# Layer 0 of a two-layer cross-attention kernel in 64x64 blocks, with the MLP in two groups and new orders on four engines

### Which function is being tuned?

```python
# layer 0, for each of 16 batches of 64 channels by 256 positions (C=64, D=256)
x_q = einsum('oc,bcn->bno', w_qk, y);  x_k = einsum('oc,bcn->bon', w_qk, x)
x_v = einsum('oc,bcn->bon', w_v, x) + b_v
attention = softmax(einsum('bnc,bcm->bnm', x_q, x_k), axis=-1)
attention = attention / (1e-07 + attention.sum(axis=1, keepdims=True))
x_r = einsum('bcn,bnm->bcm', x_v, attention)
x = x + relu(einsum('oc,bcn->bon', w_t, x - x_r) + b_t)
# layer 1: 64 queries and 64 keys of width 256 a batch, 16 heads, inner width 1024
q = layer_norm(x, ln1) @ q_w + q_b;  k = y @ k_w + k_b;  v = y @ v_w + v_b
hidden = softmax(q @ k.T / sqrt(16) + mask) @ v @ cproj_w + cproj_b + x   # by heads
return hidden + gelu(layer_norm(hidden, ln2) @ fc_w + fc_b) @ proj_w + proj_b
```

### Which lines change?

- make_u: eight 64x64 matmuls a pair, each on the half of the rows of one batch, in place of two 128x128 ones on a block-diagonal operand. evict_u reads them in two instructions, one a batch, from two PSUM banks.
- energy: eight 64x64 matmuls a pair in place of four 64x128 ones.
- quad(n): u and energy of pair n-1, w_t x of pair n-2 and gram x of pair n stand in one run.
- make_queries: by quarters of the tokens (eight times 256 wide, not four times 512), and its eviction too.
- MLP: two groups of four pairs, so 16 blocks of 512 columns in place of 8 of 512 and 16 of 256. split_ff falls into two calls, split_high and split_low, and colsum_inv into colsum_ln and colsum_inv.
- PSUM banks come from tables by pair. Pair 1 of both inputs is loaded by itself, by the scalar engine's queue.
- The orders of all four engines are rewritten.

```diff
@@ -180,7 +178,7 @@
 
             return t[2 * a:2 * b].rearrange("(n e) c m -> (e c) n m", e=2)
 
-        LOADS = [(0, 1), (1, NH), (NH, N)]
+        LOADS = [(0, 1), (1, 2), (2, NH), (NH, N)]
 
         def landed(eng, sems, n):
 
...
         HEAD_HALVES = [slice(0, H // 2), slice(H // 2, H)]
-        scores_ps = psum[:, 0:J, 0:G * P]
-        probsT_ps = psum[:, PROBST:PROBST + 2, :].rearrange("p a (b t) -> p (a b) t", t=P)
-
-
-
-        GROUPS = [(0, 4, 0), (4, 2, 0), (6, 2, 2)]
-        CTX_BANK, KEYS_BANK = [6, 7, 5, 6], [7, 7, 6, 5]
-        VALUES_BANK, QUERIES_BANK = [4, 7, 7, 5], [4, 7, 6, 4]
-        FC_BANK = [7, 6, 2, 4, 1, 3, 0, 2, 4, 0, 3, 1, 2, 4, 0, 3, 3, 2, 4, 2, 3, 0, 1, 3]
-        PROJECT_BANK = [5, 4, 5, 7, 0, 4, 5, 0]
+        def scores_ps(n):
+            return psum[:, SCORES_BANK[n]:SCORES_BANK[n] + J, 0:G * P]
+
+
+
+
+        WTX_LAG = 2
+        GROUPS = [(0, 4, 0), (4, 4, 0)]
+        GX_BANK, WTX_BANK, MIX_BANK = [0, 0, 5, 7, 1, 6, 1, 1], [6, 2, 3, 4, 2, 2, 6, 7], [4, 1, 0, 5, 0, 7, 4, 7]
+        U_BANK = [(0, 3), (5, 6), (7, 2), (1, 3), (6, 4), (1, 2), (1, 2), (0, 6)]
+        ENERGY_BANK = [(1, 2), (7, 0), (3, 0), (5, 6), (1, 3), (3, 4), (3, 5), (3, 5)]
+        CTX_BANK, KEYS_BANK = [4, 1, 7, 0], [0, 7, 6, 4]
+        VALUES_BANK, QUERIES_BANK = [0, 3, 5, 4], [7, 2, 5, 6, 5, 6, 6, 4]
+        TURN_BANK, SCORES_BANK, VEC_BANK = [2, 7, 5, 1, 5, 5, 7, 7], [4, 0, 0, 0, 0, 0, 0, 0], 4
+        PROBST_BANK = [(5, 4), (7, 4), (7, 6), (4, 5), (4, 5), (7, 4), (4, 6), (6, 4)]
+        HEADS_BANK, ATTN_BANK, HIDDEN_BANK = [4, 5, 6, 5, 5, 4, 7, 7], [7, 5, 6, 5, 7, 4, 6, 5], [6, 7, 4, 6, 5, 4, 7, 4]
+        FC_BANK = [6, 7, 4, 7, 5, 5, 6, 4, 4, 5, 4, 5, 4, 5, 4, 5]
+        PROJECT_BANK = [6, 4, 7, 5, 4, 5, 4, 5]
 
         def group_of(n):
             return next((k, g) for k, g in enumerate(GROUPS) if g[0] <= n < g[0] + g[1])
...
+            load_swapped(sp, 2)
             load_weight(sp, "k_w", wk, "k")
             load_weight(sp, "v_w", wv, "v")
-            load_swapped(sp, 2)
-            load_pairs(sp, "x", rows, x_loaded, 2)
+            load_swapped(sp, 3)
+            load_pairs(sp, "x", rows, x_loaded, 3)
             for name, at in (("ln1_w", LN1_W), ("ln1_b", LN1_B), ("q_b", Q_B), ("k_b", K_B), ("v_b", V_B),
                              ("ln2_w", LN2_W), ("ln2_b", LN2_B), ("fc_b", FC_B)):
                 load_vec(sp, 1, name, at, vec_loaded)
...
             def evict_gx(n):
-                wait(dve, "gx_made" if n == 0 else "u_made", n + 1)
-                dve.tensor_copy(gx[:, n % 2, :], halfbank(PROJ0, 0)).then_inc(S["gx_ready"], 1)
+                wait(dve, "gx_made", n + 1)
+                dve.tensor_copy(gx[:, n % 2, :], halfbank(GX_BANK[n], 0)).then_inc(S["gx_ready"], 1)
 
             def evict_u(n):
-                wait(dve, "u_made", n + 1)
+                if n + 1 < N:
+                    wait(dve, "gx_made", n + 2)
+                wait(dve, "wtx_made", n + 2 - WTX_LAG)
                 wait(dve, "scaled_u", 4 * (n - 1))
                 if n == 0:
                     dve.wait_ge(wtbv_ready, 1)
                     dve.wait_ge(zeros_ready, 2)
-                dst = uext[:, n % 2, :, :].rearrange("p j (b c) -> p j b c", b=3)[:, :, 0:3:2, :]
-                dve.tensor_tensor(dst, halfbank(PROJ0, 1).rearrange("p (j b c) -> p j b c", j=2, b=2),
-                                  wtbv[:].rearrange("p (j b c) -> p j b c", j=1, b=1)
-                                  .broadcast_to([P, 2, 2, C]), ALU.add).then_inc(S["u_ready"], 1)
+                for e in range(2):
+                    ins = dve.tensor_tensor(uext[:, n % 2, :, 2 * e * C:(2 * e + 1) * C],
+                                            psum[:, U_BANK[n][e], D:D + 2 * C].rearrange("p (j c) -> p j c", j=2),
+                                            wtbv[:].unsqueeze(1).broadcast_to([P, 2, C]), ALU.add)
+                ins.then_inc(S["u_ready"], 1)
 
             def energy_max(n, e):
...
 
-            def split_ff(k):
+            def split_at(k):
                 m, (first, count, at) = k % M, GROUPS[k // M]
-                cols, src = slice(at * P, (at + count) * P), act_ff[:, k % 2, 0:count * P]
+                return m, slice(at * P, (at + count) * P), act_ff[:, k % 2, 0:count * P]
+
+            def split_high(k):
+                m, cols, src = split_at(k)
                 wait(dve, "gelu_ready", k + 1)
-
                 if m == 0:
                     wait(dve, "mlp_made", pairs_before(k // M))
                 dve.tensor_copy(ff[0][:, m, cols], src).then_inc(S["ff_hi"], 1)
+
+            def split_low(k):
+                m, cols, src = split_at(k)
                 wait(dve, "ff_hi", k + 1)
                 dve.tensor_tensor(ff[1][:, m, cols], src, ff[0][:, m, cols].bitcast(F32),
                                   ALU.subtract).then_inc(S["ff_lo"], 1)
...
-            hidden(5); high_part(6); scores_shifted(7, 1); inverse_of_sum(6, 1); sum_of_probs(7, 0)
-            hidden_mean_var(5); split_ff(0); split_ff(1); inverse_of_sum(7, 0); high_part(7); sum_of_probs(7, 1)
-            split_ff(2); inverse_of_sum(7, 1); split_ff(3); split_ff(4); split_ff(5); hidden(6)
-            hidden_mean_var(6); split_ff(6); split_ff(7); hidden(7); hidden_mean_var(7); result(0); result(1)
-            split_ff(8); split_ff(9); split_ff(10); split_ff(11); result(2); split_ff(12); split_ff(13)
-            split_ff(14); split_ff(15); split_ff(16); result(3); split_ff(17); split_ff(18); result(4)
-            split_ff(19); split_ff(20); split_ff(21); split_ff(22); split_ff(23); result(5); result(6)
...
+            split_high(8); split_low(8); split_high(9); split_low(9); split_high(10); split_low(10)
+            split_high(11); split_low(11); split_high(12); split_low(12); split_high(13); split_low(13)
+            split_high(14); split_low(14); split_high(15); split_low(15); result(4); result(5); result(6)
             result(7)
 
...
 
             def make_u(n):
                 if n == 0:
-                    pe.wait_ge(wtv_ready, 2)
+                    pe.wait_ge(wtv_ready, 1)
+                landed(pe, x_loaded, n)
                 for j in range(2):
-                    ins = mm(psum[:, PROJ0, D + j * P:D + (j + 1) * P], rows[:, n, j * P:(j + 1) * P], wtvT[:])
+                    for c in range(2):
+                        for e in range(2):
+                            r = rows_of(e)
+                            at = D + j * C
+                            ins = mm(psum[rows_of(c), U_BANK[n][e], at:at + C],
+                                     rows[r, n, j * P + c * C:j * P + (c + 1) * C], wtvT[r, :])
                 ins.then_inc(S["u_made"], 1)
-
-            def proj(n):
-                make_gx(n)
-                make_u(n)
-
-            def proj_and_wtx(n, k):
-                wtx(k)
-                make_gx(n)
-                make_u(n)
 
             def energy(n):
                 wait(pe, "gx_ready", n + 1)
                 landed(pe, y_loaded, n)
                 for j in range(2):
-                    for e in range(2):
-                        r = rows_of(1 - e)
-                        ins = mm(halfbank(ENERGY + e, j), ys[r, n, j * P:(j + 1) * P], gx[r, n % 2, :])
-                        if j == 1:
-                            ins.then_inc(S["energy_made"], 1)
+                    for c in range(2):
+                        for e in range(2):
+                            r = rows_of(1 - e)
+                            ins = mm(psum[rows_of(c), ENERGY_BANK[n][e], j * D:(j + 1) * D],
+                                     ys[r, n, j * P + c * C:j * P + (c + 1) * C], gx[r, n % 2, :])
+                            if j == c == 1:
+                                ins.then_inc(S["energy_made"], 1)
+
+            def quad(n):
+                make_u(n - 1)
+                if n > 1:
+                    energy(n - 1)
+                wait(pe, "u_made", n)
+                if n >= WTX_LAG:
+                    wtx(n - WTX_LAG)
+                if n < N:
+                    make_gx(n)
 
             def mix(n):
                 wait(pe, "scaled_u", 4 * (n + 1))
...
 
-            def make_queries(h, g):
+            def make_queries(q, g):
                 pe.wait_ge(w_loaded["q"], 16)
-                wait(pe, "x1t_ready", 2 * NH * (h + 1))
+                wait(pe, "x1t_ready", G * 2 * (q + 1))
+                tok = slice(2 * q % NH * P, (2 * q % NH + 2) * P)
                 for c in range(G):
-                    ins = mm(bank(QUERIES_BANK[2 * h + g]), wq[:, c, g * P:(g + 1) * P], x1T[:, c, :], c == 0, c == G - 1)
+                    ins = mm(halfbank(QUERIES_BANK[2 * q + g], 0), wq[:, c, g * P:(g + 1) * P], x1T[:, c, tok],
+                             c == 0, c == G - 1)
                 ins.then_inc(S["queries_made"], 1)
 
             def scores(n):
-                wait(pe, "queries_ready", G * (n // NH + 1))
+                wait(pe, "queries_ready", G * (n // 2 + 1))
```

(70 more changed lines are left out.)

258 lines of the change are left out of this document (112 added, 146 removed).

### Where does the old version spend its time?

The page is one execution under the profiler, slowest core; times in us unless marked ns, Lnnn a source line. Parts: engine busy times, 40 slices in busy tenths (PEclk is TensorE's granted clock), DMA queues, the critical chain, the costliest instruction groups (busy, mean ns, idle before and its releaser), DMA issues.

```text
span 147.6 us, 3966 instructions
## 1 busy us (share of the span) xinstructions
PE 139.1 (94%) x1464; PEld 106.2 (72%) x1464; DVE 111.7 (76%) x262; ACT 96.2 (65%) x236; POOL 85.1 (58%) x143
## 2 busy tenths in 40 slices
PE   7999999999999999989998899999679999999992
PEld 7666556656653785765666678787569999999992
DVE  2386789989786799999999889759995386866511
ACT  3953575758969689969899898895665027334100
POOL 7026467998886762872688988985935244600000
PEclk9999999999999999999999999999999999999999
DMA  3899700020003000022000000200000021011021
GB/s 83 230 251 269 251 4 0 4 75 2 0 12 104 30 0 0 4 73 75 0 4 2 4 4 0 71 4 0 0 0 4 0 73 36 4 36 36 0 68 43
DMA packets 6630, 6.87 MB, mean 47 GB/s; under 512 B 894, under 2 KB 6036, under 8 KB 6612
## 3 DMA queue, kind: packets, MB, share of 16 engines
q1 hardware_dynamic: 6148, 6.10, 14.8%
q0 software_dynamic: 160, 0.26, 0.7%
q10 hardware_dynamic: 304, 0.26, 0.6%
HBM read 5.57 MB, written 1.05 MB: 45 GB/s over the span
## 4 chain that ended last, share of the span: by engine, by line
PE 62%; DVE 9%; POOL 8%; ACT 7%; issue 6%; DMA 4%; SPq 2%; DVEq 0%; ACTq 0%
PE psum L786 57%; DMA ys<-in_ctx_dram 4%; POOL hidT_lo L377 2%; DVE ff_lo L734 2%; ACT hidf L405 2%; POOL probs L367 2%; PE psum L884 2%; DVE ff_hi L732 2%; PE psum L946 1%; SPq L235 1%; PE psum L892 1%; POOL wpj_lo L331 1%; POOL rows L372 1%; ACT hidT_hi L513 1%; DVE xn L662 1%
## 5 line engine op out<-in xcount | busy, mean ns | idle before, releaser
L520 ACT ACTIVATE ys<-psum,vec 128x256 f32<-128x256 f32 (+1 forms) x24 | 12.9, 546 | 17.1 <-DVE ff_lo L734 9.9
L367 POOL TENSOR_TENSOR probs<-probs,pinv 128x512 f32<-128x512 f32 x16 | 17.4, 1093 | 11.2 <-DVE pinv L692 11.1
L456 ACT ACTIVATE att<-psum,nmax 128x256 f32<-128x256 f32 x32 | 14.8, 476 | 8.9 <-DVE nmax L631 8.9
L786 PE MATMUL psum<-wpj_hi,ff_hi 128*128 128x256 f32 x64 | 18.2, 285 | 0.1
L339 POOL TENSOR_SCALAR us<-uext,rinv 128x128 f32<-128x128 f32 x32 | 13.1, 422 | 8.9 <-DVE rinv L636 8.5
L786 PE MATMUL psum<-wpj_lo,ff_hi 128*128 128x256 f32 x64 | 17.8, 278 | 0.0
L786 PE MATMUL psum<-wpj_hi,ff_lo 128*128 128x256 f32 x64 | 17.8, 278 | 0.0
L786 PE MATMUL psum<-hidT_hi,wfc_hi 128*128 128x256 f32 (+1 forms) x48 | 15.9, 332 | 0.8 <-POOL hidT_lo L377 0.8
L732 DVE CAST ff_hi<-ys 128x256 fp32r<-128x256 f32 (+1 forms) x24 | 12.4, 516 | 4.3 <-ACT ys L520 4.3
L734 DVE TENSOR_TENSOR ff_lo<-ys,ff_hi 128x256 fp32r<-128x256 f32 (+1 forms) x24 | 15.0, 625 | 0.8
L786 PE MATMUL psum<-att,us 128*64 128x256 f32 x128 | 15.6, 385 | 0.0
(11 more groups left out here) (124 smaller groups left out, 381.4 us busy)
## 6 DMA issues: line engine op xcount, KB each, us to landing
wstage<-in_L_xattn_fc_w_dram SPq DMA_DIRECT2D x4, 256.0 KB, 4.6
wstage<-in_L_xattn_proj_w_dram SPq DMA_DIRECT2D x4, 256.0 KB, 2.8
out_dram<-rows SPq DMA_DIRECT2D x8, 128.0 KB, 1.7
ys<-in_ctx_dram SPq DMA_DIRECT2D x2, 256.0 KB, 6.6
rows<-in_x_dram SPq DMA_DIRECT2D x1, 512.0 KB, 7.9
rows<-in_x_dram SPq DMA_DIRECT2D x1, 384.0 KB, 3.4
ys<-in_ctx_dram SPq DMA_DIRECT2D x2, 192.0 KB, 4.6
wk<-in_L_xattn_k_w_dram SPq DMA_DIRECT2D x1, 256.0 KB, 5.4
```

The source lines that it names most:

```text
L367: pool.tensor_tensor(half, half, pinv[:, n % 2, HEAD_HALVES[i]].unsqueeze(2).broadcast_to([P, H // 2, C]), ALU.mult).then_inc(S["probs_rea ...
L456: act.activation(att[:, n % 2, e, j, :], halfbank(ENERGY + e, j), ACT.Exp, bias=nmax[:, n % 2, e, j:j + 1], accum_out=rsum[:, n % 2, e, j: ...
L520: act.activation(act_ff[:, k % 2, 0:width], psum[:, FC_BANK[k], 0:width], ACT.Gelu_apprx_tanh, bias=col(FC_B + k % M)).then_inc(S["gelu_re ...
L786: return pe.matmul(dst, lhsT, rhs, start=start, stop=stop)
```

### How fast was the old version?

| | |
|---|---|
| time, median of 3 runs (lowest to highest) | 149.43 us (149.15 to 149.47) |
| profiled execution: its own time, its span | 149.71 us, 147.6 us |
| TensorE (PE) busy | 139.1 us, 94% |
| VectorE (DVE) busy | 111.7 us, 76% |
| ScalarE (ACT) busy | 96.2 us, 65% |
| GpSimd (POOL) busy | 85.1 us, 58% |
| granted TensorE clock | 1.00 over the whole span |

### What was expected?

The prediction took TensorE to bound the kernel, busy 10.00 of 10 us from 20 to 60 us. Its terms, -3.5 (layer 0) + 1.9 (MLP stall) - 1.5 (idle) = -3.1 us, gave 146.3 us, 80% range 143.5 to 149.6.

### What happened to the run time?

The kernel now needs 3.6% more time.

The changed kernel takes 154.78 us (median of 4, 153.41 to 155.67), the kernel before 149.45: a ratio of 1.036, 95% interval 1.025 to 1.047. It is slower by some 5 us. Measured again on another chip it took 153.73 us against 149.61, a ratio of 1.030 (1.023 to 1.038), some 4 us. The executions of the kernel before fall into two groups about 3 us apart (149.15 to 149.47 and 152.64 here), so the experiments are compared by their faster executions too. The profiled execution took 155.67 us, its span is 153.6 us (before: 147.6).

A forecast was written before the change was run, and what follows sets the result against it.

The forecast's parts named there:

- a stall in the MLP: Second MLP group: VectorE splits a block in 1.68 us, slower than TensorE's 1.4, so TensorE stalls, costing 1.9 us.
- less idle time: TensorE's old idle from 60 to 90 and 100 to 110 us (2.2 and 2.1 us) shrinks by perhaps 1.5 us.
- The size of the saving: Layer 0, u, energy, w_t x and gram x on TensorE: 0.4 to 0.5 us a pair, 3.5 us for eight.
- That it lies on the path: Layer 0, 20 to 60 us: what the change takes from TensorE shortens the kernel, as long as VectorE follows; 3.5 us.
- The sentence on the slower side: VectorE, 9.1 to 9.8 of 10 from 60 to 90 us, turns the gain into waits, stall stays: 151 us; slower 0.18.
- The clock: Rival from the experiments: changed kernel lost time because TensorE ran at half pace until 17.5 us, against 6.2 before; no chance given.

The follow-up runs named there:

- repetition: The changed kernel measured once more with no edit, for another trace: 153.73 us (153.50 to 155.24), its profiled execution 155.24 us.
- late weight splits: Changed kernel with ten more dummy matmuls and mask_rows() moved back, plus MLP weight splits 4 to 7 moved behind the last scores_shifted: 156.07 us.

### Why was the prediction wrong?

**The forecast.** It said 146.3 us, faster, against 149.4 before; measured are 154.8 and, on another chip, 153.7. It rested on TensorE being full (10.00 us busy of 10) from 20 to 60 us, so that work taken from it in layer 0 would shorten the kernel, 3.5 us, and on two smaller terms, +1.9 us for a stall in the MLP and -1.5 us for less idle time.

**The size of the saving was right.** u, the energies, w_t x and gram x of a pair take 1.68 us in place of 2.29, so 0.6 us a pair where 0.4 to 0.5 was forecast.

**That it lies on the path was wrong, and this is the step that failed.** The forecast took 3.5 us saved on TensorE as 3.5 us off the kernel, on the condition that VectorE follows. In the changed kernel with ten more dummy matmuls at the start, u and the energies were given back operands of 128 columns: TensorE was busy 1.8 us more and the kernel took 0.4 us more (154.00 and 153.59). So this work of TensorE in layer 0 does not set the time of the changed kernel. What stands in its place are waits. Between 10 and 60 us TensorE idles 6.0 us against 0.1 (measured with the mask conversion moved back, see below), and 4.7 us of this ended with an instruction of VectorE. Whether TensorE alone held the old kernel there was not tested.

The sentence on the slower side, that VectorE's load turns the gain into waits, at 151 us, named this mechanism, though it put VectorE's limit at 60 to 90 us and the waits came before 60. The new orders put more on VectorE between 10 and 60 us, 45.0 busy of 50 us against 41.8: all eight splits of the MLP weights (5.0 us) where five were (2.1 us), and two evictions of u a pair where one was. With four of the eight moved behind the softmax, and GpSimd's four with them, the scores of pair 7 began 1.7 us earlier. Some of the busy time is stretched, as where VectorE's normalisation of layer 1's input (xn) and GpSimd's weight split run together in the first profile of the changed kernel:

```profile
32.39 1.39 POOL L337 TENSOR_TENSOR wfc_lo<-wstage,wfc_hi 128x512 fp32r<-128x512 f32 x1
32.58 1.35 DVE L671 TENSOR_SCALAR xn<-rows,x_mv,x_rstd_t 128x256 f32<-128x256 f32 x1
```

It takes 1.35 us where its median is 0.49, and TensorE waited 1.3 us for it. The Trainium skill ("SBUF — State Buffer", who interferes with whom) calls this an exclusive lock on a port pair that the two engines share; the trace is in line with it, since VectorE's instruction ends only 0.15 us after GpSimd's. But removing this one wait moved nothing at the end.

**The main cause: before the last scores TensorE waits longer than it saves.** The start of the scores of pair 7, the last of the softmax, divides each trace:

| us | kernel before | changed, mask moved back | changed, as it is (repetition) |
|---|---|---|---|
| TensorE busy up to the scores of pair 7 | 83.7 | 80.3 | 81.4 |
| TensorE idle up to them | 3.7 | 9.8 | 11.5 |
| scores of pair 7 start | 87.37 | 90.03 | 92.91 |
| from there to the end of the span | 60.2 | 60.3 | 60.3 |

Against the kernel before, the one with the mask moved back has 3.5 us less work and 6.1 us more waiting up to there, which make the 2.7 us by which the second span is longer than the first (150.3 and 147.6). The two kernels with ten more dummies at the start say the same: 3.1 us less work, 5.0 us more waiting, spans of 151.5 and 149.6.

*The attention mask's conversion, moved ahead of pair 1 of layer 0, adds 1.3 us and in some executions more.* VectorE works its list in order and stood 3.40 us before this call until the load landed at 17.55 us. Moving the call back brought the fastest execution from 153.41 to 152.14 us and the profiled one from 155.24 to 152.39. Of these 2.9 us about 1.5 (an estimate from the durations) are a fall of TensorE's clock to half, behind the 3.51 us in which it had stood idle for the mask. The medians (153.73 and 153.34, on different chips) spread too far to confirm the gain. The same call moved early in the old kernel, where VectorE then waited 2.28 us, made its fastest execution 1.3 us slower. With the ten dummies, where the wait was only 0.20 us, moving it gained nothing. The forecast looked at durations and at no landing time.

*What stays, some 3 us, are the other waits of layer 0.* TensorE waited 0.4 to 1.4 us for each of six results (the low part of the keys' input, u, xn, the mix, the exponentials, and GpSimd's scaled u). Only the wait for xn was tried, by another order of TensorE's calls, and it came back in two other places. The orders, the PSUM banks, the order of the loads and the width of the blocks changed together, and no run has one of them alone. Which of them makes the waits stays open.

**The MLP stall did not come, and the regrouping shows no net cost.** Forecast were 1.68 us a block for VectorE's splits and 1.9 us of stall. The second group took 1.12 us a block, less than the 1.4 us of TensorE: the 763 and 917 ns of the old trace were read where GpSimd worked beside, and where it did not, the same two instructions took 0.41 and 0.69 us in the old trace too. Counted from project(0), the first output block of the MLP, the rest of the changed kernel is 1.7 us longer (37.6 and 35.9 us), but that is work of TensorE that the old order had done ahead of this point. From the scores of pair 7 to the end, all traces but two take 60.2 or 60.3 us, with the old groups or the new; the exceptions are 60.0 with the 128-wide operands and 63.1 with the late weight splits. TensorE has 55.1 and 55.4 us of work there. VectorE has 31.9 us left in the changed kernel and 39.8 in the old one, so a cost of the regrouping may be hidden by work that was done earlier; no run changed the groups alone. The idle time between 60 and 110 us, expected to shrink by 1.5 us, stayed: 4.4 us before, 4.6 after.

**The clock was a rival and is not the main cause.** In the profile of the changed kernel matmuls ran at half pace until 17.0 us, 11 us longer than in the profile before. Yet the execution that had them at full pace from 4.4 us took 155.24 us against 155.67, held by the mask and then by the fall of the clock behind it, and with the mask moved back and an early clock the kernel still took 152.39. Part of the spread between executions of one kernel (149 to 153 us for the kernel before) may be the clock's; no trace of a 153 us execution shows it.

### What carries over to other kernels?

A full engine is not a bound by itself: if a second one stands at 85 to 90% in the same stretch, ask how much it would need to be if the first were faster, before a saving is counted. When an order is rewritten, hold every call that needs a load against the time that load lands, for one early call on an in-order engine stops everything behind it. To find where two orders part, count from a point behind which the engine that is followed has the same left to do: from project(0) the MLP looked 1.7 us dearer, from the last scores both kernels needed the same time and all of the loss lay before them.

### What did the runs show of the hardware that was not expected?

TensorE's pace at the start differs between executions of one program: in the changed kernel the same 16 energy matmuls took 1.99 us in one and 1.09 us in another, while the granted clock was shown as 1.00 in both. It stayed at half pace until 17.0 us although TensorE was busy 8.95 of the first 10 us and nearly all of the next 7. It also falls again in the middle of a kernel: behind 3.51 us in which TensorE stood idle the granted clock was 0.50 from 22 to 24 us, and sixteen matmuls took 2.48 us in place of 1.95.

With 64x64 blocks, sixteen matmuls of energies need 0.86 us from start to next start where eight of 64x128 need 1.06 us. That is 0.20 us a pair; u gained 0.36 (0.64 to 0.28 us), where half of the operand had been zeros. Beside GpSimd an instruction of VectorE can take nearly three times its time: 1.35 us against a median of 0.49.
